# A feed-forward relu divided between VectorE and ScalarE in a pipelined decoder

### What is the reference?

```python
def step(t, p):                      # L = 6 layers, H = 16 heads, D = 64, FF = 512
    tn = _ln(t, norm_g, norm_b)
    t = _mha(tn, tn, skv, sq, sow, sob, tgt_mask) + t
    tn = _ln(t, norm_g, norm_b)
    t = _mha(src, tn, ckv, cq, cow, cob, src_mask) + t
    tn = _ln(t, pg, pb)
    t = t + (jax.nn.relu(tn @ w1 + b1) @ w2 + b2)
    return (t, None)
```

### Which lines change?

The relu's blocks 0 and 1 stay on VectorE at the old place in its list. Blocks 2 and 3 go to ScalarE, between `ca_query_copy(0, 0)` and the first group of `exps`, and wait there for `feed_up` and for VectorE's half. `feed_down` waits for both halves. In the diff the first `relu_up` is of ScalarE and the second of VectorE. The bank is handed to its next user by VectorE's semaphore, and the bias weights are reloaded after `down_done`. The last items of the final block get a slightly different order on four engines.

```diff
-        w_up, w_b1, w_pre = Weight("up", up_done), Weight("b1", hid_ready), Weight("pre", ff.tnT_ready)
+        w_up, w_b1, w_pre = Weight("up", up_done), Weight("b1", down_done), Weight("pre", ff.tnT_ready)
...
                     def feed_down(k):
                         need(hid_ready, k)
+                        need(hid_ready_act, k)
                         need(w_down.ready, k)
...
                     if is_body(n, 2):
                         l3_project(3, c0)
+                        l3_probs(4, s0)
                         l3_turn(5, s1, (l3.t_ready, 2))
-                        l3_probs(4, s0)
+                        l3_values(4, s0)
                         l3_query(5, c1, (l3.q_ready, 5))
-                        l3_values(4, s0)
+                        l3_project(4, s0)
                         l3_scores(5, s1)
-                        l3_project(4, s0)
...
                     def relu_up(k):
                         need(up_done, k)
+                        need(hid_ready, k)
                         need(w_b1.ready, k)
                         need(down_done, k - 1)
-                        for c in range(NF):
+                        for c in range(NF // 2, NF):
                             last = nc.scalar.activation(hid[:, c, :], pj[0][:, c * S:(c + 1) * S], ACT.Relu, bias=b1[:, c:c + 1])
-                        last.then_inc(hid_ready, 1)
+                        last.then_inc(hid_ready_act, 1)
...
                     if live(n, 0):
                         ca_query_copy(0, 0)
+                    if live(n, -3):
+                        relu_up(-3)
                     if live(n, 2):
                         sa_exps(0, 2)
...
                     def relu_up(k):
                         need(up_done, k)
                         need(w_b1.ready, k)
                         need(down_done, k - 1)
-                        for c in range(NF):
+                        for c in range(NF // 2):
                             last = nc.vector.tensor_scalar(hid[:, c, :], pj[0][:, c * S:(c + 1) * S], b1[:, c:c + 1], 0.0,
                                                            ALU.add, ALU.max)
                         last.then_inc(hid_ready, 1)
```

More of the change, by code:

```diff
@@ L847, in decoder @@
         sa_out, ca_out, ff_out = sem("sa_out"), sem("ca_out"), sem("ff_out")
-        up_done, hid_ready, down_done = sem("ff_up_done"), sem("ff_hid_ready"), sem("ff_down_done")
+        up_done, hid_ready, hid_ready_act, down_done = (sem(f"ff_{k}") for k in ("up_done", "hid_ready", "hid_ready_act", "down_done"))
         class Weight:
@@ L1665, in body @@
                         l3_xT(5, s1)
+                        l3_attT(4, s0)
                         l3_qT(5, c1)
-                        l3_attT(4, s0)
                         l3_exp(5, s1)
@@ L2073, in body @@
                         l3_add(2, pv_b)
+                        l3_add(3, c0)
                         l3_pT(4, s0)
-                        l3_add(3, c0)
                         l3_top(5, s1)
                         l3_norm(5)
+                        l3_add(4, s0)
                         l3_pT(5, pv_b)
-                        l3_add(4, s0)
                         l3_add(5, c1)
```

### What did one profiled run look like?

How to read it: one execution, slowest core, us unless ns; L and a number is a source line. 1 busy time by engine, 2 the same in 40 slices (tenths; PEclk the granted TensorE clock), 3 DMA queues, 4 the chain that set the end, 5 groups by cost and what they waited for, 6 DMA issues and landing times.

```text
span 2161.3 us, 94660 instructions
## 1 busy us (share of the span) xinstructions
PE 2105.5 (97%) x31012; PEld 1794.4 (83%) x31012; DVE 1746.3 (81%) x8710; ACT 1772.9 (82%) x7347; POOL 1431.8 (66%) x2631
## 2 busy tenths in 40 slices
PE   7789999999999999999999999999999999999997
PEld 5667888888888888888888888888888888888875
DVE  3558888888888888888888888888888888888865
ACT  2268888888888888888888888888888888888863
POOL 1246776776766767777677677776676777767743
PEclk9999999999999999999999999999999999999999
DMA  7534444544444555444554444454444454444432
GB/s 175 127 99 100 109 97 104 135 119 122 103 101 107 128 124 126 98 101 103 130 128 119 105 105 99 119 133 123 107 97 105 119 133 118 108 101 107 97 80 59
DMA packets 279547, 241.33 MB, mean 112 GB/s; under 512 B 45020, under 2 KB 271428, under 8 KB 279492
## 3 DMA queue, kind: packets, MB, share of 16 engines
q1 hardware_dynamic: 279412, 240.18, 46.5%
q10 hardware_dynamic: 80, 0.49, 0.1%
HBM read 31.89 MB, written 1.05 MB: 15 GB/s over the span
## 4 chain that ended last, share of the span: by engine, by line
PE 90%; POOL 1%; issue 1%; ACT 1%; DVE 1%; POOLq 0%; DVEq 0%; ACTq 0%
PE bank L1167 57%; PE bank L1223 17%; PE bank L1259 8%; PE bank L1249 7%; POOL L_probs L1737 1%; ACT L_c_probs L1545 0%; ACT L_probs L1545 0%; PE bank L1292 0%; PE bank L1320 0%; PE bank L1288 0%; PE bank L1310 0%; DVE L_masked L1867 0%; POOL L_c_probs L1737 0%; DVE L_c_masked L1867 0%; PE bank L1348 0%
## 5 line engine op out<-in xcount | busy, mean ns | idle before, releaser
L1545 ACT ACTIVATE L_probs<-L_masked,L_least 128x128 f32<-128x128 f32 x1536 | 593.0, 392 | 6.0 <-DVE L_least L1867 6.0
L1545 ACT ACTIVATE L_c_probs<-L_c_masked,L_c_least 128x120 f32<-128x120 f32 x1536 | 582.5, 388 | 0.0
L1737 POOL TENSOR_TENSOR L_c_probs<-L_c_probs,L_c_part 128x480 f32<-128x480 f32 x384 | 376.8, 992 | 234.0 <-DVE L_c_part L1886 234.0
L1737 POOL TENSOR_TENSOR L_probs<-L_probs,L_part 128x512 f32<-128x512 f32 x384 | 391.3, 1040 | 97.7 <-DVE L_part L1886 97.7
L1867 DVE CUSTOM_DVE_ANT_0 L_masked<-bank,L_sa_mask_now 128x128 f32<-128x128 f32 x1536 | 342.1, 284 | 14.6 <-issue 13.4
L1867 DVE CUSTOM_DVE_ANT_0 L_c_masked<-bank,L_ca_mask_now 128x120 f32<-128x120 f32 x1536 | 329.2, 275 | 8.7 <-ACT L_c_probs L1545 4.0
L1545 ACT ACTIVATION_READ_ACCUMULATOR L_c_probs<-L_c_masked,L_c_least 128x1 f32 x1536 | 296.0, 193 | 0.0
L1545 ACT ACTIVATION_READ_ACCUMULATOR L_probs<-L_masked,L_least 128x1 f32 x1536 | 294.4, 192 | 0.0
L1945 DVE STREAM_TRANSPOSE L_blocks<-L_probs 128x1024 f32<-128x1024 f32 x192 | 238.6, 1243 | 9.2 <-POOL L_probs L1737 7.6
L1945 DVE STREAM_TRANSPOSE L_c_blocks<-L_c_probs 128x1024 f32<-128x1024 f32 x192 | 233.8, 1218 | 0.9 <-POOL L_c_probs L1737 0.9
L1223 PE MATMUL bank<-L_kT,L_qT 64*128 64x128 f32 x3072 | 223.1, 285 | 3.0 <-DVE L_least L1867 3.0
(11 more groups left out here) (187 smaller groups left out, 4304.6 us busy)
## 6 DMA issues: line engine op xcount, KB each, us to landing
L_pT<-L_blocks SPq DMA_DIRECT2D x768, 128.0 KB, 2.6
L_c_pT<-L_c_blocks SPq DMA_DIRECT2D x768, 128.0 KB, 2.6
comb_q<-in_caqT SPq DMA_DIRECT2D x6, 512.0 KB, 4.0
comb_o<-in_L_xattn_ca_ow SPq DMA_DIRECT2D x6, 512.0 KB, 5.7
L_cq<-L_cq_all SPq DMA_DIRECT2D x12, 256.0 KB, 2.8
L_sa_wo<-in_L_xattn_sa_ow SPq DMA_DIRECT2D x6, 512.0 KB, 3.9
L_co<-L_co_all SPq DMA_DIRECT2D x6, 512.0 KB, 3.3
L_w<-in_L_xattn_ff_w SPq DMA_DIRECT2D x12, 256.0 KB, 2.9
```

The lines of the kernel that those rows point to most:

```text
L1545: last = nc.scalar.activation(probs[g // 2][:, g % 2 * GH + j, :, 0:w], masked[g % 2][:, j, :].rearrange("q (b c) -> q b c", b=BLK), ACT.E ...
L1737: nc.gpsimd.tensor_tensor(these, these, over, ALU.mult).then_inc(ready[g], 1)
```

### How long did it take before?

| what | value |
|---|---|
| median of 3 runs (range) | 2168.94 us (2162.78 to 2169.06) |
| the profiled execution: time, span | 2163.31 us, 2161.3 us |
| granted TensorE clock | 0.995 |
| PE (matmul) busy | 2105.5 us, 97% of the span |
| ACT (ScalarE) busy | 1772.9 us, 82% |
| DVE (VectorE) busy | 1746.3 us, 81% |
| POOL (GpSimd) busy | 1431.8 us, 66% |
| the chain that ended last | PE 90%, every other engine 1% or less |

### What was predicted before the run?

The prediction took TensorE as the bound, busy 97% of the span. Some 94 of 96 turns would each pay 1.9 us: 2168.94 + 94 x 1.9 = 2348 us, range 2312 to 2395 us.

### Did it help?

Slower: a run takes 7.9% more time than it did.

The kernel after takes 2335.2 us (median of 4 runs, 2333.57 to 2338.65), the kernel before 2168.09 us (4 runs). The ratio is 1.0788, 95% interval 1.0769 to 1.0807; the two medians alone give 1.0771. The kernel after is slower by 167 us.

A forecast was written before the change was run, and what follows sets the result against it.

The forecast's parts named there:

- The work would fit into ScalarE's idle time, its place does not: ScalarE's list: two added relu blocks fit its idle time, but waiting there starts the softmax exponentials 3.06 us later.
- The size of ScalarE's half: ScalarE's two relu blocks: about 0.35 us each, start to start, so the half runs from 1010.6 to 1011.3.
- From the exponentials to TensorE: Exponentials end at 1017.5, the L_oT copy at 1018.1 instead of 1015.28; the output projection starts about 1.9 us late.
- A second delay of nearly the same size runs beside the first: VectorE's reciprocal waits for half the exponentials until 1014.5, delaying the feed-forward add that frees a bank for TensorE.
- The delay is not made up: TensorE's list leads in order from output projection to next feed_up, so each turn grows by 1.9 us.
- The way to no loss that it named: ScalarE reaches the relu later in the settled pipeline, hiding feed_up's wait; time near 2165 us; within 0.3% given chance 0.03.
- The new order of the last items: At the kernel's end: the changed order is worth a few us at most.

### Why the time rose by 167 us, and where the prediction missed in size

**The cause.** The change puts ScalarE's half of the feed-forward relu in its list ahead of four groups of softmax exponentials that were ready to run. ScalarE's input to the relu comes later than that: TensorE's feed_up has not ended, and VectorE's half goes first. In the trace of before the exponentials began at 1008.24 and feed_up ended at 1009.89. So ScalarE stands still for 2.29 us in 93 turns, and with its own 0.52 us of relu the exponentials start 2.91 us later than before. 1.1 us of this lay in slack; 1.80 us reach TensorE, and a turn grows from 20.58 to 22.38 us. 93 x 1.80 = 167 us, and the measured times are 2335.2 against 2168.09 us (ratio 1.0788, interval 1.0769 to 1.0807). The wait is shown to be the cause: with all four blocks of the relu back on VectorE and nothing left on ScalarE but the wait at that place, the kernel took 2335.53 us. With the halves kept divided and ScalarE's half only moved behind two groups of exponentials, it took 2194.09 us against 2166.71 before. The feed-forward's own path is not the cause: feed_down starts 2.95 us after the start of feed_up in the kernel before and in the kernel after alike.

**"The work would fit into ScalarE's idle time, its place does not": right.** Two relu blocks cost ScalarE 0.52 us a turn, and in the place without a wait the loss was 27 us, of which 20 go with feed_down starting 0.22 us late in each of 93 turns.

**The size of ScalarE's half: the term that was too large.** The prediction took 0.35 us for each block, from ScalarE's 128x128 copy with gain and bias out of PSUM, and so 0.70 us for a half. The two blocks take 0.52 us from start to start (1016.23 to 1016.75), 0.26 us each. With VectorE's half and its hand-over 0.69 us (1015.54 to 1016.23) instead of 0.66, the exponentials came 2.91 us later and not 3.06. The Trainium skill, page "ScalarE: Activation LUTs", section "What ACT_TABLE_LOAD costs", gives about 280 ns + 0.833 ns a column for an activation with its bias from memory, of which about 93 ns overlap back to back; by that a block would be about 0.29 us, an estimate, closer to the measured 0.26 than the 0.35 that was taken.

**From the exponentials to TensorE: right.** The four groups of exponentials and the copy of L_oT behind them were to end, and the output projection that reads it to start, 6.81 us after the exponentials begin (1011.30 to 1018.11); it was 6.78 us (1016.75 to 1023.53). So the projection, put 8.2 us after the end of feed_up, came after 8.04 us (6.29 us before), and nearly all of the difference is the relu's 0.15 us. The projection was late by 1.75 us and not 1.9, and a turn grew by 1.80 us, 0.05 us more than the projection alone. With 93 turns and not 94 this is 167 us and not 179 us, nearly the whole distance between the 2348 us forecast and the 2335.2 us measured; the rest is the start from 2168.94 us where the median of before is now 2168.09 us. The range of 2312 to 2395 us held it.

**"A second delay of nearly the same size runs beside the first": right.** One route from the late exponentials goes over the copy of L_oT, which the output projection reads, the other over VectorE's reciprocal and the feed-forward add, which frees a bank. In the kernel after the profile names only the second, 1.48 us a turn in 91 turns. With the reciprocal moved behind the add that wait was gone and the time did not fall (2336.86 us): TensorE waited 1.58 us for the copy instead. With the copy alone moved ahead of the last group of exponentials it took 2323.41 us. Only with both moved did the loss drop, to 105 us (2273.19 against 2168.4 us before). Most of what remained goes with a third step that the prediction did not have: ScalarE's copy of the cross-attention output, L_c_oT, also stands behind the late exponentials, and TensorE's transposition behind the output projection waited for it, 0.76 us a turn of the 1.07 us that were left.

**"The delay is not made up": right.** TensorE's list leads in order from the output projection to the next feed_up, and that to the next relu. From the projection to the next feed_up it took 13.25 us before and 13.31 us after, so nothing was won back there. The order of the halves shows the loop at work: with ScalarE's half first and VectorE's second, ScalarE's standstill was 0.70 us shorter (1.59 us), the output projection came 0.69 us sooner after feed_up, and the time fell by 67 us to 2268.15 us, where 93 x 0.69 = 64 us.

**The way to no loss that it named did not come.** ScalarE was to come to the relu later in the settled pipeline. It did not: in both traces it waits for TensorE just ahead, at L_ff_tnT (0.44 us in this turn, 93 times), and its copy of L_cqT, the last step ahead of the relu, starts 1.09 us ahead of feed_up before (1007.76 and 1008.85) and after (1013.36 and 1014.45).

**Left open.** The new order of the last items was forecast to be worth a few us at most. It was in all six kernels of the experiments, so no run isolates it. From the start of the last matmul of the last feed_down to the end, the kernel before took 8.8 us (2152.5 to 2161.3) and the kernel after 10.5 us (2323.2 to 2333.7); how much of these 1.7 us is the order is not shown. Of the 27 us lost with ScalarE's half behind two groups of exponentials, 7 are not traced to a place.

### What carries over to other kernels?

Before a piece of work goes to another engine, look up when its input is ready and where that engine's list stands at this time: in an in-order list, 0.52 us of work put 2.3 us ahead of its input costs the wait and not the work. Put it behind work that is ready (here 141 of 168 us came back by moving two lines). And when by the profile TensorE waits for one thing only, see what else its next steps need and how late that ends, before you mend it: here the output projection behind that wait began 0.10 us after the end of another late copy, and taking the wait away gave nothing.

### What was not expected of the hardware?

A 128x128 relu on ScalarE out of PSUM takes 0.26 us from start to start, the affine copy of the same shape with gain and bias from memory 0.35 us (1007.41 to 1007.76 in the trace of before). ScalarE's 128x512 copies out of PSUM followed each other after 0.47 us when they had fallen behind (1022.85 and 1023.32 in the trace of after), though each shows 0.58 us; in the trace of before they were 0.85 us apart, with 0.26 us of waiting for TensorE in front (1014.68 and 1015.53). So an engine that was late caught up a little at its copies.
